# Attention's two token halves in one PSUM bank

**Profiler page.** How to read it: one execution, slowest core, us unless ns; L and a number is a source line. 1 busy time by engine, 2 the same in 40 slices (tenths; PEclk the granted TensorE clock), 3 DMA queues, 4 the chain that set the end, 5 groups by cost and what they waited for, 6 DMA issues and landing times.

```text
span 1147.3 us, 14927 instructions
## 1 busy us (share of the span) xinstructions
PE 1135.8 (99%) x4990; PEld 925.7 (81%) x4990; DVE 799.1 (70%) x1171; ACT 650.4 (57%) x1168; POOL 264.6 (23%) x351
## 2 busy tenths in 40 slices
PE   7999999999999999999999999999999999999998
PEld 5788888888888888888888888888888888877775
DVE  6977767667667677666667766677767677556646
ACT  5755655555555555555555555555555566555552
POOL 7511512133231212020212121211111143102200
PEclk9999999999999999999999999999999999999999
DMA  4100100000000000000000000000000011000002
GB/s 159 56 28 28 51 17 17 29 28 28 29 28 28 28 28 28 28 28 29 28 28 29 28 28 28 29 28 29 25 15 17 28 56 56 28 1 29 1 1 74
DMA packets 37932, 36.69 MB, mean 32 GB/s; under 512 B 3040, under 2 KB 37856, under 8 KB 37856
## 3 DMA queue, kind: packets, MB, share of 16 engines
q1 hardware_dynamic: 37040, 34.95, 9.6%
q10 hardware_dynamic: 816, 0.79, 0.2%
HBM read 33.63 MB, written 2.10 MB: 31 GB/s over the span
## 4 chain that ended last, share of the span: by engine, by line
PE 95%; DVE 1%; issue 0%; ACT 0%; DVEq 0%; ACTq 0%
PE acc L1015 11%; PE acc L1016 11%; PE acc L1017 11%; PE v_ps L1015 8%; PE v_ps L1016 8%; PE v_ps L1017 8%; PE e_ps L1015 5%; PE e_ps L1016 5%; PE e_ps L1017 5%; PE g_ps L1015 5%; PE g_ps L1016 5%; PE g_ps L1017 5%; PE e_ps L1088 0%; PE e_ps L1096 0%; PE v_ps L1144 0%; PE g_ps L1133 0%
## 5 line engine op out<-in xcount | busy, mean ns | idle before, releaser
L1015 PE MATMUL acc<-h_hi,wd_hi 128*128 128x512 f32 x576 | 225.4, 391 | 0.0
L1016 PE MATMUL acc<-h_hi,wd_lo 128*128 128x512 f32 x576 | 224.4, 390 | 0.0
L1017 PE MATMUL acc<-h_lo,wd_hi 128*128 128x512 f32 x576 | 224.4, 390 | 0.0
L573 ACT ACTIVATE silu<-g_ps 128x512 f32<-128x512 f32 x144 | 86.1, 598 | 226.2 <-PE g_ps L1017 226.2
L567 ACT ACTIVATE v_ps<-g_ps 128x512 f32<-128x512 f32 x144 | 84.0, 583 | 189.3 <-PE g_ps L1017 189.3
L817 DVE TENSOR_TENSOR gate<-e_ps,v_part 128x512 f32<-128x512 f32 x144 | 99.4, 690 | 121.9 <-PE e_ps L1017 121.4
L835 DVE SCALAR_TENSOR_TENSOR v_ps<-silu,gates,v_ps 128x512 f32<-128x512 f32 x144 | 108.6, 754 | 93.8 <-PE v_ps L1017 92.4
L1015 PE MATMUL v_ps<-xs_hi,wq_hi 128*128 128x512 f32 x432 | 168.9, 391 | 2.5 <-DVE up L822 2.4
L1016 PE MATMUL v_ps<-xs_hi,wq_lo 128*128 128x512 f32 x432 | 168.6, 390 | 0.0
L1017 PE MATMUL v_ps<-xs_lo,wq_hi 128*128 128x512 f32 x432 | 168.4, 390 | 0.0
L432 POOL TENSOR_TENSOR wd_hi<-raw_d,zero 128x256 fp32r<-128x256 f32 x80 | 55.2, 690 | 422.5 <-PE acc L1017 420.5
(11 more groups left out here) (172 smaller groups left out, 1907.0 us busy)
## 6 DMA issues: line engine op xcount, KB each, us to landing
raw_d<-in_L_cond_Wd SPq DMA_DIRECT2D x35, 256.0 KB, 3.6
raw<-in_L_cond_Wg SPq DMA_DIRECT2D x34, 256.0 KB, 2.6
raw<-in_L_cond_Wu SPq DMA_DIRECT2D x34, 256.0 KB, 3.2
out_x<-x_nat SPq DMA_DIRECT2D x8, 256.0 KB, 2.1
x_nat<-in_x SPq DMA_DIRECT2D x7, 256.0 KB, 5.9
raw<-in_L_cond_Sg SPq DMA_DIRECT2D x5, 256.0 KB, 2.6
raw<-in_L_cond_Su SPq DMA_DIRECT2D x5, 256.0 KB, 2.9
raw_d<-in_L_cond_Sd SPq DMA_DIRECT2D x5, 256.0 KB, 3.7
```

The lines of the kernel that those rows point to most:

```text
L573: nc.scalar.activation(silu0[:, i % 2, :], g_ps[:], ACT.Silu).then_inc(silu0_done, 1)
L1015: nc.tensor.matmul(ps, w_hi, a_hi, start=start, stop=False, skip_group_check=True)
L1016: nc.tensor.matmul(ps, w_lo, a_hi, start=False, stop=False, skip_group_check=True)
L1017: return nc.tensor.matmul(ps, w_hi, a_lo, start=False, stop=stop, skip_group_check=True)
```

**Timings so far.**

| what | before |
|---|---|
| time, median of 3 | 1149.08 us |
| time of the profiled execution | 1149.36 us |
| its span | 1147.3 us |
| TensorE (PE) busy | 1135.8 us, 99% |
| VectorE (DVE) busy | 799.1 us, 70% |
| ScalarE (ACT) busy | 650.4 us, 57% |
| GpSimd (POOL) busy | 264.6 us, 23% |
| PE in the chain that ended last | 95% of the span |
| products of `attn`, 16 instructions | 592 ns each (median) |
| products of `score_cols`, 32 instructions | 247 ns each (median) |
| tanh, 4 instructions | 684 to 686 ns each (median) |

**Task.**

```python
# first layer, per expert e (and once for the shared one)
expert_outs = einsum('ebsf,efd->ebsd', silu(h @ Wg[e]) * (h @ Wu[e]), Wd[e])
x = x + (1 - sg) * einsum('be,ebsd->bsd', gating_probs, expert_outs) + sg * shared
# second layer
attn_in = tanh(einsum('bsd,da->bsa', x, W1) + b1)      # A = 64
scores  = einsum('bsa,a->bs', attn_in, v)
p       = softmax(where(mask, scores[:, None, :], -1e30), axis=-1)
x       = x + einsum('bjl,bld->bjd', p, x) / cnt[..., None]
```

**Change tried.** Both token halves of a batch are projected into the same bank `e_ps`: the first half into partitions 0 to 63, the second into 64 to 127. `W1` lies in the middle of a buffer of three times its width with zeros on both sides; one window of 128 columns is [W1, 0], another [0, W1], and the four products of 128 output partitions accumulate in one group. One tanh reads the bank. `attnT` becomes 128 partitions by 512 columns, and a block of 128 columns of it holds token block j above and j + 4 below; against a two-column `v_sb` (v and zeros, zeros and v) one product gives both score columns. The bias and `v` are loaded twice, and GpSimd clears the four zero parts. For batch 0, both halves are now projected in `first_bank`.

```diff
-        W1_sb = sb("W1_sb", [P, KD, A])
-        b1_sb = sb("b1_sb", [A, 1])
-        v_sb = sb("v_sb", [A, 1])
+        assert NT * A == P
+        W1_sb = sb("W1_sb", [P, KD, 3 * A])
+        b1_sb = sb("b1_sb", [P, 1])
+        v_sb = sb("v_sb", [P, NT])
...
-            attnT.append(place(f"attnT{b}", [A, S], F32, at))
-            at += S * 4
+            attnT.append(place(f"attnT{b}", [P, BANK], F32, at))
+            at += BANK * 4
...
-            sp.dma_start(W1_sb[:], W1.rearrange("(k p) a -> p k a", p=P)).then_inc(l1_loaded, 16)
-            sp.dma_start(b1_sb[:], b1.unsqueeze(1)).then_inc(l1_loaded, 16)
-            sp.dma_start(v_sb[:], v.unsqueeze(1)).then_inc(l1_loaded, 16)
+            sp.dma_start(W1_sb[:, :, A:2 * A], W1.rearrange("(k p) a -> p k a", p=P)).then_inc(l1_loaded, 16)
+            for t in range(NT):
+                sp.dma_start(b1_sb[t * A:(t + 1) * A, :], b1.unsqueeze(1)).then_inc(l1_loaded, 16)
+                sp.dma_start(v_sb[t * A:(t + 1) * A, t:t + 1], v.unsqueeze(1)).then_inc(l1_loaded, 16)
...
+                for side in range(NT):
+                    const(nc.gpsimd.memset(W1_sb[:, :, 2 * side * A:(2 * side + 1) * A], 0.0))
+                    const(nc.gpsimd.memset(v_sb[(1 - side) * A:(2 - side) * A, side:side + 1], 0.0))
...
-            def tanh(b, t):
-                act.wait_ge(attn_done, b * NT + t + 1)
-                nc.scalar.activation(attnT[b][:, t * BANK:(t + 1) * BANK], ATTN[t][0:A, :], ACT.Tanh,
-                                     bias=b1_sb[:, 0:1]).then_inc(tanh_done, 1)
+            def tanh(b):
+                act.wait_ge(attn_done, b + 1)
+                nc.scalar.activation(attnT[b][:], e_ps[:], ACT.Tanh, bias=b1_sb[:, 0:1]).then_inc(tanh_done, 1)
...
-            def attn(b, t):
-                pe.wait_ge(acc_read[t], KD * acc_of_b[b])
-                for k in range(KD):
-                    mm = nc.tensor.matmul(ATTN[t][0:A, :], W1_sb[:, k, :],
-                                          xT[:, b, k, t * BANK:(t + 1) * BANK], start=k == 0, stop=k == KD - 1)
+            def attn(b):
+
+                for t in range(NT):
+                    pe.wait_ge(acc_read[t], KD * acc_of_b[b])
+                    for k in range(KD):
+                        mm = nc.tensor.matmul(e_ps[:], W1_sb[:, k, (1 - t) * A:(1 - t) * A + P],
+                                              xT[:, b, k, t * BANK:(t + 1) * BANK], start=t == 0 and k == 0,
+                                              stop=t == NT - 1 and k == KD - 1, skip_group_check=True)
                 mm.then_inc(attn_done, 1)
 
             def score_cols(b):
 
-                pe.wait_ge(tanh_done, (b + 1) * NT)
-                for j in range(NJ):
-                    mm = nc.tensor.matmul(COL[:, j:j + 1], attnT[b][:, j * P:(j + 1) * P], v_sb[:, 0:1],
-                                          start=True, stop=True)
+                pe.wait_ge(tanh_done, b + 1)
+                n = NJ // NT
+                for j in range(n):
+                    mm = nc.tensor.matmul(COL[:, j::n], attnT[b][:, j * P:(j + 1) * P], v_sb[:], start=True, stop=True)
                 mm.then_inc(col_done, 1)
...
-            bank_users = {L1_AT: ((tanh_done, 1), (tanh_done, 2)),
+            bank_users = {L1_AT: ((tanh_done, 1), None),
...
                 if k == 0:
-                    attn(0, 0)
+                    attn(0)
...
-                if k in range(4):
+                if k in range(1, 4):
                     pe.wait_ge(silu0_done, L1_AT + k + 2)
-                if k == 0:
-                    attn(0, 1)
-                elif k == 1:
+                if k == 1:
...
-            attn(1, 0)
-            attn(1, 1)
+            attn(1)
```

More of the change, by code:

```diff
@@ L308, in cond_resid_kernel @@
         L1_AT = end_of_b[0] + LAG + 1
-        ATTN = [e_ps, g_ps]
         X1 = [[e_ps, g_ps, g_ps, e_ps], [g_ps, e_ps, g_ps, e_ps]]
@@ L320, in weights @@
             return hi[:, n % RING % (RING // 2)], lo[:, n % RING % (RING // 2)]
-        CONST_STEPS = 1 + 2 + 2 + 1 + 1 + 1 + 1 + 6 + 3 + 3 + B * (2 + 4 + 6 + 3)
+        CONST_STEPS = 2 * NT + 1 + 2 + 2 + 1 + 1 + 1 + 1 + 6 + 3 + 3 + B * (2 + 4 + 6 + 3)
         SQ = {7: 0, 5: 1, 6: 2, 3: 3}
@@ L469, in flags @@
             def flags():
-                pool.wait_ge(l1_loaded, 4 * 16)
+                pool.wait_ge(l1_loaded, (2 + 2 * NT) * 16)
                 const(nc.gpsimd.tensor_copy(ptype[:], ptype_i[:]))
@@ L661, in first_bank @@
                 if k == 0:
-                    tanh(0, 0)
+                    tanh(0)
                 elif k == 1:
@@ L672, in second_bank @@
             def second_bank(k):
-                if k == 0:
-                    tanh(0, 1)
-                elif k == 1:
+                if k == 1:
                     copy_row(0)
@@ L721, in _ @@
             exp_probs(0, range(NJ))
-            for t in range(NT):
-                tanh(1, t)
+            tanh(1)
             copy_col(1)
```

**After the run.** The edit hardly moved the run time (-0.31%).

The kernel after takes 1145.52 us (median of 12 executions, 1145.05 to 1146.84); the kernel before, in the same comparison, 1149.48 us (12 executions, 1147.34 to 1151.23). The ratio is 0.9969, 95% interval 0.9961 to 0.9977: 4.0 us or 0.31% faster. The interval runs from 0.23% to 0.39% faster, so whether the gain is above 0.3% is not settled.

The account below looks back on a forecast made before the run. TensorE was taken to bound the kernel, busy for 1135.8 of 1147.3 us. Terms: 1149.08 - 1.94 (score-column products) + 0.3 (stall at batch 0's projection) = 1147.4 us, range 1145.3 to 1149.3.

Parts of the forecast that it names:

- the likeliest case: Whole kernel: 1147.4 us, with score-column products saved, a stall added and no change of clock; 0.80 for within 0.3%.
- the case in which the low clock goes: Behind batch 0's score columns: the shorter run of near-empty products spares the 1.2 GHz stretch, giving 1145.7 us; one chance in three.
- The case of a gain over 0.3%: Whole kernel: faster by over 0.3%, chance 0.16, against 0.80 within 0.3% and 0.04 slower.
- The bound: Whole kernel: TensorE busy for 1135.8 of 1147.3 us, the chain of waits running through it for 95% of the span.
- The products: Score columns, both batches: eight products become four in each, 0.97 us off twice, 1.94 us in all.
- its second half: Tail: one tanh behind both halves starts no earlier, so the score columns' start stays; what follows moves up by the shortening.
- The joined projection: Batch 0, near 1024 us: projecting both halves at once makes TensorE wait for VectorE's sums, adding about 0.3 us.
- The clock: Behind batch 0's score columns: granted clock 0.54 for 3.7 us; at 2.4 GHz 1.7 us less, one chance in three.
- the forecast's base: Whole kernel before the change: 1149.08 us, the time from which the forecast's sum started.
- The way to the other side: Strongest slower outcome: unhidden weight loads plus another low-clock stretch, 1149.9 us; chance 0.04 of slower.
- Wider weights that do not hide: Projection: wider weight loads not hidden behind the products, 0.05 us on 16 loads, 0.8 us.
- A second low stretch behind a longer projection: Longer projection run: a second stretch of low clock comes with it, costing 1.7 us.

Follow-up runs that it names:

- run 7: No run number: in "the run 7 us behind the projection" it is batch 0's eight score-column products, put back alone in the kernel after; 1146.41 us, ratio 0.9982.

**Why the prediction was right in the range and wrong in the likeliest case.**

The main cause of the measured 4 us is twofold. About 2.3 us are work and change-overs taken off TensorE's path: the lowest time fell from 1147.34 to 1145.05 us, and in the profiled executions the shorter runs of score-column products (0.99 us in batch 0, 0.93 in the tail) and the joined projection of batch 0 (0.25) make 2.2 us. The other part is that TensorE's clock no longer falls to its 1.2 GHz level behind the score columns. With eight products in both batches, 19 of 49 executions had a mean granted clock of 0.997 or less, and they were at 1149.9 us in the median against 1147.9 us for the others; with four in both, none of 21 had it. In the profiled execution of the kernel before, 3.7 us at a clock of 0.54 cost 1.7 us.

Averaged over executions the clock is worth less than in that one: 19 of 49 times 1.9 us (the difference of the two groups' means) is 0.7 us. The mean fell by 3.15 us, from 1148.95 us (those 49) to 1145.80 us (the 21); the 4.0 us between the medians are more, because the median of the kernel before lies among its slower executions.

The forecast was 1147.4 us in a range of 1145.3 to 1149.3; measured were 1145.52 us, 0.2 us above the lower end. The time fell by more than twice what the likeliest case said (1.7 us), and the time was in the range only because the range reached down to the case in which the low clock goes. The case of a gain over 0.3%, where the median came to lie (0.31%), had a chance of 0.16.

- **The bound.** That TensorE's order of work sets the time held: every product removed showed in the time. With eight products put back in batch 0 alone the lowest time rose from 1145.28 us (same chip) to 1146.00 us, and the way from the score columns to their transpose from 5.03 to 5.93 us; with eight put back in batch 1 alone the lowest time was 1145.81 us.
- **The products.** The forecast took 0.97 us off twice. By the timelines a run took 1.94 us before and 0.95 (batch 0) and 1.05 us (batch 1) after; the tail from score columns to the end shortened by 0.93 us. The step held, and so did its second half: with one tanh behind both halves the tail's score columns started no earlier after the projection (4.54 us before, 4.60 after).
- **The joined projection.** The forecast added 0.3 us for TensorE's wait for VectorE's sums at batch 0. The wait is there, 0.26 us, but the term has the wrong sign: projection to score columns took 11.49 us instead of 11.74. What was left out is what each place costs beside its products. Before, from the last product ahead of a projection to the second down product behind it took 2.52 us, here at the second place (at the first too, from 1021.85 to 1024.37 us):

```profile
1028.05 0.39 PE L1017 MATMUL v_ps<-xs_lo,wq_hi 128*128 128x512 f32 x1
1028.37 1.93 PE L1088 MATMUL g_ps<-xT,W_sb 128*64 128x512 f32 x4
1030.23 0.50 PE L1015 MATMUL acc<-h_hi,wd_hi 128*128 128x512 f32 x1
1030.57 0.40 PE L1016 MATMUL acc<-h_hi,wd_lo 128*128 128x512 f32 x1
```

  Joined, the same landmarks are 4.43 us apart:

```profile
1021.70 0.40 PE L1018 MATMUL v_ps<-xs_lo,wq_hi 128*128 128x512 f32 x1
1021.93 1.88 PE L1091 MATMUL e_ps<-xT,W_sb 128*128 128x512 f32 x4
1024.08 1.98 PE L1091 MATMUL e_ps<-xT,W_sb 128*128 128x512 f32 x4 [0.26 <-DVE xT L850]
1025.49 0.79 PE L1016 MATMUL acc<-h_hi,wd_hi 128*128 128x512 f32 x1
1026.13 0.40 PE L1017 MATMUL acc<-h_hi,wd_lo 128*128 128x512 f32 x1
```

  Two places (5.04 us) hold two ordinary neighbours more than one, which at 0.23 us each make 0.46 us; 5.04 - 0.46 - 4.43 = 0.15 us is saved although the 0.26 us of wait are in the 4.43. So the second place had cost about 0.4 us beside its products. The other 0.1 us is spread over the products between projection and score columns, and no run shows its cause. The step that failed here is "a stall of about 0.3 us" taken for the whole price of joining.
- **The clock.** The forecast named the stretch with a clock of 0.54, priced it at 1.7 us and set 1145.7 us for the case that it goes; but it gave this case one chance in three. The likeliest case, 1147.4 us, was 1.9 us too high, and 2.3 us when the 0.4 us are counted by which the kernel before was slower in the comparison (1149.48 us) than in the forecast's base (1149.08). The clock is 1.7 us of the 2.3, the term of the joined projection 0.55. The forecast took the low clock for a fixed thing that the kernel either has or loses. The runs show that it came in 19 of 49 executions of the kernel before, that it stood behind the score columns of batch 0 in one trace and behind those of the tail in another (with four products in batch 0 and eight in the tail), and that no execution with four products in both batches had it. The tail's run of eight products, which had a clock of 1.00 in the one trace at hand, was a second such place that the forecast did not see: with eight products there alone, 5 of 10 executions had the low clock, and were at 1149.2 us and more where the others were at 1146.4 us and less. Against an execution with an equally late start the one in the trace lost about 1.5 us by it. The thought that shorter runs might spare the kernel the low clock was right, though it rested on one place in one trace; that the length of batch 0's run is not enough by itself is new: with the projection joined, eight products in batch 0 alone brought it in 0 of 10.
- **The way to the other side.** Wider weights that do not hide, 0.8 us, did not come: the loads took 190 ns instead of 136, the projection products stayed at 592 ns, and in the tail all eight instructions took 3.70 us from the first start, against 3.65 before. A second low stretch behind a longer projection did not come either.

On the clock the Trainium skill, page "TensorE: Matmul & The Clock Gate", section "What's actually happening", says that the activity window behind it runs freely and does not restart with a kernel, so that one and the same kernel meets it differently from run to run. The runs agree in so far as the same program had the low stretch in some executions and not in others, 19 of 49; what was different in these executions no run shows. The same page, section "HAM oscillation — how this bites in real kernels", puts a fall of the clock down to gaps in TensorE's work; here the records before the fall show TensorE busy for 2.50 of 2.50 us (1034.0 to 1036.5 us of the kernel before), 1.8 us of them in products of one column, and the measurement decides: a stretch that counts as fully busy was followed by the low clock.

**What to carry to other kernels.**

A run of products with one column can cost more than its own time. Here about 2 us of it, within a kernel that is otherwise dense, was followed by 3 to 4 us at half the clock in four to five executions of ten, in four of the five kernels that had such a run; half the length (of one or of two columns) was followed by it in none of 31. The fifth kernel, with the run 7 us behind the projection, had it in none of 10, so the surroundings count too; how, is open. When such products can be packed (more rows, more columns each), the packing may save more than their own time. And when one trace shows a low clock somewhere, look at the granted clock of every execution before forecasting: one trace tells neither how often it comes nor where else it may. And compare means or groups beside medians: when the executions fall into two sets, the median can jump from one to the other. Joining two small pieces of work into one place saves what the second place costs beside its products (about 0.4 us here), which is to be set against the wait that it may open (0.26 us).

**What the runs showed that was not expected.**

The start of the kernel has two forms. Of the eight profiled executions four have the one and four the other. In one the clock is low between 12 and 20 us; in the other it is full there and falls between 20 and 30 us, and batch 0's projection then starts some 2 us later. Windows of the kernel after in one execution, and below of the same kernel in another:

```profile
12.00:20.00 8.00, 6.62 (x20) 4.19 (x18) 7.48 (x10) 4.56 (x8) 7.43 (x11) 0.79 0.68 220
```

```profile
12.00:20.00 8.00, 5.20 (x18) 3.07 (x18) 7.48 (x9) 4.15 (x8) 7.44 (x11) 1.00 0.65 207
20.00:30.00 10.00, 8.10 (x34) 6.59 (x34) 8.05 (x9) 6.07 (x11) 9.26 (x11) 0.83 0.21 69
```

The first has its projection at 1021.93 us, the second at 1023.77 us, and their executions took 1145.39 and 1146.97 us. The one trace of the kernel before has the early form; a kernel that differs from it only by the score products left out had the late one (batch 0's projection at 1023.97 us), and 8 of the 30 executions of the kernel before at a clock of 0.998 or 0.999 took 1149.15 to 1149.87 us where the others took 1148.08 at most. So both forms seem to come with it too. The two traces compared above, before and after, both have the early form, and so the form has no part in their difference. It spreads the executions by up to 2 us, and it is why lowest times are compared here beside medians. What decides between the forms no run shows.
